# Layer 1's experts: a ring of twelve gathered blocks, filled in attention's last two turns

### What is the reference?

```python
xn = _layernorm(x, axis=-1)
x = x + _L1_attn_ref(xn, ...) + _L1_ffn_ref(xn, ...)

def _L1_ffn_ref(x, gate_w, wg, wu, wd, sg, su, sd):       # E=8 experts, K=2, I=128
    scores = softmax(einsum('th,eh->te', xf, gate_w))
    topk_w, topk_i = lax.top_k(scores, K)
    topk_w = topk_w / sum(topk_w)
    cw = zeros_like(scores).at[arange(T)[:, None], topk_i].add(topk_w)
    hgated = silu(einsum('th,ehi->eti', xf, wg)) * einsum('th,ehi->eti', xf, wu)
    y = einsum('te,eth->th', cw, einsum('eti,eih->eth', hgated, wd))
    shared = silu(xf @ sg) * (xf @ su) @ sd
    return y + shared
```

### What does the change do?

The ring of gathered blocks of layer 1 grows from eight to twelve; it no longer uses the four blocks in `XN` but four in `sh_dn` and eight in `Y1` and `Y2`. Twelve gathers are issued in the last two turns of attention (eight in the last but one, one at each step, four in the last), where twelve list scatters of the last sequences stood; these twelve scatters come behind attention, followed at once by the fetch of the second part's lists. Then gathers go on with tile 12, and the store of tile j minus 13 follows gather j (before: j minus 7). The wait for the last stored normed rows moves to the first tile of part two. `FY` and `FO` now use semaphores of earlier stages.

```diff
--- before.py
+++ after.py
@@ -26,7 +26,8 @@
 DOUBLED = (5, 8, 11, 12, 13)
 LAG = 3
 RING = 4
-AHEAD1 = 8
+AHEAD1 = 12
+EARLY_GATHERS = 12
 YDEEP = 8
 
 BLOCK = 32
@@ -50,7 +51,7 @@
 UPS = {6 * n - 4: n for n in range(1, 14)}
 FINALS = {NH + 8 + 2 * n: n for n in range(8)}
 EARLY = len(UPS) + 1
-BEHIND = 7
+BEHIND = 7, 13
 MH, MP, MS, TAPS = 4, 64, 64, 4
 PIECES = 3
 I0, I1S, I1 = 512, 256, 128
@@ -402,7 +403,9 @@
     BT = [SG[0][:, :], BT1]
     CT = [SG[1][:, :], CT1]
     WM = HTt[0][:, :, :].rearrange("p i (a t) -> p (i a) t", t=P).rearrange("p (c h) t -> p c h t", h=MH)
-    XG = [XN[v % 2][:, v // 2, :] for v in range(RING)] + [sh_dn[:, v, :] for v in range(AHEAD1 - RING)]
+    XG = ([XN[v % 2][:, v // 2, :] for v in range(RING)],
+          [sh_dn[:, v, :] for v in range(I0 // P)] + [y[u][:, c, :] for y in (Y1, Y2) for u in range(2) for c in range(CH)])
+    assert len(XG[1]) == AHEAD1
     XGT = [xT[u][:, :, 0:P] for u in range(2)]
     sh_flat = sh_gu[:, :, :].rearrange("p k n -> p (k n)")
     SE0 = sh_flat[:, RING * D:RING * D + I0]
@@ -540,8 +543,8 @@
     A["y"] = [[ev(f"a_y{u}{k}", 0, 16) for k in range(TOPK)] for u in range(2)]
     s_fill = sem("attention_fill")
     s_hmask = sem("head_mask")
-    FY = [ev(f"fin_y{u}", 0, 16) for u in range(4)]
-    FO = [ev(f"fin_out{k}", 1, 16, "sync") for k in range(2)]
+    FY = [ev(f"a_y{u // 2}{u % 2}", 0, 16, None, NSEQ // 2) for u in range(4)]
+    FO = [ev(f"norm_stored{k}", 1, 16, None, NSEQ // len(XN0) + NSEQ // 2) for k in range(2)]
     FC = ev("fin_done")
     FCH = Chain(pair_chain, 1, 2 * NSEQ)
 
@@ -837,7 +840,7 @@
             x["xt"].wait(eng, j, ring)
             col = list_column(j) if l == 0 else j
             x["got"][j % ring].mark(eng.indirect_dma_start(
-                XG[j % ring], None, xn_rows[l], bass.IndirectOffsetOnAxis(slot_tok[:, col:col + 1], 0)))
+                XG[l][j % ring], None, xn_rows[l], bass.IndirectOffsetOnAxis(slot_tok[:, col:col + 1], 0)))
 
         def store_tile(l, j):
 
@@ -850,11 +853,11 @@
         eng.wait_ge(s_slots, 1)
         for v in range(len(XN0)):
             N[0]["stored"][v].wait(eng, NSEQ // len(XN0) - 1)
-        for j in range(NJ + BEHIND):
+        for j in range(NJ + BEHIND[0]):
             if j < NJ:
                 gather_tile(0, j)
-            if BEHIND <= j < NJ + BEHIND - 1:
-                store_tile(0, j - BEHIND)
+            if BEHIND[0] <= j < NJ + BEHIND[0] - 1:
+                store_tile(0, j - BEHIND[0])
         eng.wait_ge(s_sp, 3 + 2 * PIECES)
         EX[0]["dn"].wait(eng, NJ - 1)
         decay_factors(of(0), range(PIECES))
@@ -886,26 +889,30 @@
                 if m is not None and step < 3:
                     list_tokens(1, m, part * 3 + step, 6)
                 if b and not a:
-                    if step < 2:
-                        list_tokens(1, NSEQ // 2 - 2, 2 + step, 4)
-                    elif step >= 4:
-                        list_tokens(1, NSEQ // 2 - 1, step - 4, 4)
+                    if step == 0:
+                        eng.wait_ge(s_slots, 2)
+                        for u in range(2):
+                            N[1]["stored"][u].wait(eng, SPLIT // 2 - 1)
+                        A["comb"].wait(eng, NSEQ - 1)
+                    gather_tile(1, step)
+                if d and not b and step < 4:
+                    gather_tile(1, 8 + step)
             if a and a.n == SPLIT + 2:
                 fetch_lists(1)
         static(NSEQ, 4, attention)
 
-        eng.wait_ge(s_slots, 2)
-        for u in range(2):
-            N[1]["stored"][u].wait(eng, NSEQ // 2 - 1)
-        for j in range(N1 + BEHIND):
-            if j == AHEAD1:
-                fetch_lists(2)
+        list_tokens(1, NSEQ // 2 - 2, 1, 2)
+        list_tokens(1, NSEQ // 2 - 1, 0, 1)
+        fetch_lists(2)
+        for j in range(EARLY_GATHERS, N1 + BEHIND[1]):
             if j == NH:
                 eng.wait_ge(s_slots, 3)
+                for u in range(2):
+                    N[1]["stored"][u].wait(eng, NSEQ // 2 - 1)
             if j < N1:
                 gather_tile(1, j)
-            if j >= BEHIND:
-                store_tile(1, j - BEHIND)
+            if j >= BEHIND[1]:
+                store_tile(1, j - BEHIND[1])
 
 
     @block.scalar
@@ -2132,7 +2139,7 @@
                     A["add"].wait(eng, NSEQ - 1)
                 b = bank[4 + l * r.u]
                 for k in range(KD):
-                    ins = eng.transpose(b[:, k * P:(k + 1) * P], XG[r.n % ring][:, k * P:(k + 1) * P], ident[:, :])
+                    ins = eng.transpose(b[:, k * P:(k + 1) * P], XG[l][r.n % ring][:, k * P:(k + 1) * P], ident[:, :])
                 x["xt"].mark(ins)
 
 
```

### What does the profiler show before the change?

One profiled execution on the slowest core, in us unless ns is written; L12 is line 12 of the kernel. 1 busy time (PEld: TensorE's weight loads), 2 busy tenths in 40 slices (PEclk: granted clock), 3 DMA queues, 4 the chain that ended last, 5 costly groups with the idle time before them and its releaser, 6 DMA issues.

```text
span 1399.4 us, 30128 instructions
## 1 busy us (share of the span) xinstructions
PE 1317.0 (94%) x10684; PEld 1035.5 (74%) x10684; DVE 912.8 (65%) x3115; ACT 511.4 (37%) x1096; POOL 653.5 (47%) x801
## 2 busy tenths in 40 slices
PE   6999999999999999899999889999998988999985
PEld 5888889888888888666766556666665657888875
DVE  4666535555555555499998788888888863333356
ACT  2222122222222222333343356565555544444431
POOL 2456323333333332455554144545444464777772
PEclk9999999999999999999999999999999999999998
DMA  9951941111111114600000111010101001233367
GB/s 340 214 58 32 88 103 50 50 47 46 47 46 50 50 46 156 189 1 0 0 0 0 53 40 45 27 47 25 47 25 32 10 2 54 98 103 103 128 228 239
DMA packets 77446, 102.05 MB, mean 73 GB/s; under 512 B 13021, under 2 KB 65260, under 8 KB 77312
## 3 DMA queue, kind: packets, MB, share of 16 engines
q1 hardware_dynamic: 59200, 62.35, 17.8%
q0 software_dynamic: 18112, 37.93, 8.4%
HBM read 64.26 MB, written 35.98 MB: 72 GB/s over the span
## 4 chain that ended last, share of the span: by engine, by line
PE 77%; DVE 10%; issue 6%; POOL 5%; DMA 2%; ACT 1%; SPq 0%; DVEq 0%; POOLq 0%
PE score L1891 44%; PE mixed L1891 17%; PE side L1891 10%; DVE score L1731 4%; PE side L2135 2%; POOL y_rows L847 1%; PE side L1901 1%; POOL lists L777 1%; PE mixed L2345 1%; DVE ARENA L1739 1%; DMA XN<-xn_rows,slot_tok 1%; DVE WGU L1731 1%; POOL ARENA L812 1%; DVE X L1848 1%; POOL XN L839 1%
## 5 line engine op out<-in xcount | busy, mean ns | idle before, releaser
L839 POOL DMA_INDIRECT XN<-xn_rows,slot_tok x106 | 108.2, 1020 | 217.9 <-PE side L2135 191.9
L1731 DVE CUSTOM_DVE_ANT_0 score<-score,future_b 128x128 f32<-128x128 f32 (+1 forms) x512 | 167.6, 389 | 42.0 <-PE score L1891 41.5
L847 POOL DMA_INDIRECT y_rows<-sh_gu,slot_row x144 | 144.8, 1006 | 87.0 <-ACT sh_gu L1040 49.4
L875 POOL TENSOR_SCALAR_AFFINE_SELECT ARENA<-ARENA 128x256 f32<-128x256 f32 x256 | 102.6, 424 | 156.5 <-ACT ARENA L1080 156.0
L1891 PE MATMUL score<-xT,HT 128*128 128x128 f32 x912 | 167.0, 275 | 0.0
L1080 ACT ACTIVATE ARENA<-score 128x768 f32<-128x768 f32 x128 | 103.9, 812 | 133.5 <-PE score L1891 133.2
L1891 PE MATMUL score<-ARENA 32*128 32x256 f32 (+1 forms) x2048 | 126.6, 353 | 24.5 <-DVE WGU L1731 13.3
L777 POOL DMA_INDIRECT lists<-token_no,w_in x128 | 125.2, 978 | 34.8 <-issue 30.4
L1891 PEld LDWEIGHTS score<-xT,HT 128*128 128x128 f32 x912 | 133.9, 192 | 0.0
L812 POOL TENSOR_TENSOR ARENA<-tri_le,DT 128x1024 bf16<-128x1024 bf16 x48 | 90.2, 1893 | 89.0 <-PE mixed L1891 35.8
L1040 ACT ACTIVATE sh_gu<-mixed 128x256 f32<-128x256 f32 x144 | 55.2, 383 | 207.4 <-PE mixed L1891 207.3
(11 more groups left out here) (309 smaller groups left out, 2814.0 us busy)
## 6 DMA issues: line engine op xcount, KB each, us to landing
WGU<-in_gu SPq DMA_DIRECT2D x8, 1024.0 KB, 13.5
WGU<-y_rows SPq DMA_DIRECT2D x32, 256.0 KB, 3.0
ARENA<-y_rows SPq DMA_DIRECT2D x32, 256.0 KB, 4.0
xn_rows<-XN SPq DMA_DIRECT2D x24, 256.0 KB, 3.4
X<-in_u SPq DMA_DIRECT2D x16, 256.0 KB, 5.8
ARENA<-in_dn SPq DMA_DIRECT2D x8, 512.0 KB
x_parked<-X SPq DMA_DIRECT2D x4, 1024.0 KB
X<-x_parked SPq DMA_DIRECT2D x4, 1024.0 KB
```

The costliest lines, as they stand in the source:

```text
L839: x["got"][j % ring].mark(eng.indirect_dma_start(XG[j % ring], None, xn_rows[l], bass.IndirectOffsetOnAxis(slot_tok[:, col:col + 1], 0)))
L847: x["out"][j % YRING[l]].mark(eng.indirect_dma_start(y_rows[g], bass.IndirectOffsetOnAxis(slot_row[:, col:col + 1], 0), yo(l, j), None))
L875: ins = eng.affine_select(out=m, in_=m, compare_op=ALU.is_ge, fill=0.0, base=0, pattern=[[0, 2], [1, P]], channel_multiplier=-1)
L1731: ins = eng.tensor_tensor_reduce(s, s, future, -1.0, BIG, ALU.add, ALU.min, NM[:, c, j, at:at + 1])
```

### How long did it take before?

| what | value |
|---|---|
| time, median of 3 (lowest to highest) | 1400.25 us (1396.36 to 1402.04) |
| span of the profiled execution | 1399.4 us |
| busy over the span: PE, PEld, DVE, ACT, POOL | 94%, 74%, 65%, 37%, 47% |
| last two attention turns, experts, end | about 1128 to 1157, 1158 to 1384, to 1399 us |
| 1220 to 1240 us (experts) | PE 19.62, PEld 17.63, DVE 7.17, ACT 7.89 us busy, POOL 15.20 us in 16 instructions |
| 1340 to 1360 us (experts and `finish`) | PE 17.75, PEld 15.86, DVE 11.77, ACT 7.48 us busy, POOL 15.00 us in 16 instructions |
| 1380 to 1399 us (end) | PE 7.70, DVE 13.64 us busy |
| POOL, idle before the last two mask steps of attention | 2.34 and 1.15 us, for ACT |
| last gather, last store issued | 1362.47, 1379.33 us |

### Did it help?

The edit hardly moved the run time (-0.35%).

The changed kernel takes 1395.66 us (median of 20 executions, 1392.76 to 1403.57), the kernel before 1401.32 us (median of 20, 1395.95 to 1407.46): ratio 0.9965, 95% interval 0.9954 to 0.9977. A second comparison on another occasion gave 0.9977 (0.9959 to 0.9996). The change is faster, by 3 to 5 us.

What follows compares the result with a forecast made beforehand. It took POOL's indirect DMAs (1.28 us each) and PE as nearly full in the experts. Gains of 5 to 6 us there and 1 to 2 before them made about 7.5 us: 1392.5 us, range 1386 to 1400.

Steps and rivals of the forecast that it cites:

- faster by over 0.5%: Whole kernel: the outcome given the highest chance, 0.55.
- within 0.5%: Whole kernel: time within 0.5% of the kernel before, chance 0.39.
- PE would keep 14.7 us per group: Experts, eight groups behind the first: 14.7 us each instead of 15.5 at POOL's pace, 8 x 0.8 = 6.4 us.
- the forecast had priced 7.2: Experts: PE's visible price of POOL's pace, 7.2 us of waiting for gathered blocks.
- 3 us between the last scatter's issue and the fetch: Behind attention: scatters end at 1172.6, some 3 us of landing put the fetch at 1176 instead of 1180.6.
- the lists 4 us earlier: Start of the experts: second lists, for which DVE waited 3.1 us, arrive about 4 us earlier.
- 2 us saved in the first group: First group of the experts, where the lists came late: about 2 us gained.
- the store of tile 54, which the first `finish` needs, 4 to 5 us earlier: POOL's queue in the experts: store 54 only 4 to 5 us earlier, so not all of the gain arrives.
- the groups with `finish` stay as they are: Late experts: groups with `finish` (17.2 us where it joins) and the end of 15 to 20 us unchanged.
- store 54 would cap the gain: First `finish`: it needs store 54, only 4 to 5 us earlier, so experts gain 5 to 6 us.
- strongest way to slower: Last-turn gathers delay PE's masks; landing wait and late stores push the first `finish` back: about 1407 us; slower by over 0.5%: 0.06.
- one DMA at each step instead of two: Attention: twelve DMAs replace twelve but evenly; POOL idled 3.5 us before the last masks; 1 to 2 us gained.

### Why was the prediction right in the time and wrong in a step of it?

The prediction was 1392.5 us from 1400.25, 7.5 us less, range 1386 to 1400; measured were 1395.66 us against 1401.32, 5.7 us less by the medians and 4.9 by the ratio of 0.9965. Direction and range hold; the gain was sized a third to a half too large, and more than twice too large by the second comparison (3.3 us). The likeliest outcome was said to be "faster by over 0.5%" (0.55); the ratio of 0.9965 is in the next one, within 0.5% (0.39). That the time came near is in part luck: one term was larger than forecast, and two that were counted as gains or as nothing were losses.

In what follows a group is six turns of TensorE (PE), from the up product of one shared expert to that of the next; PE takes one tile of 128 list entries per turn. POOL (GpSimd) issues all gathers of tiles and all stores of result rows in one fixed order. Store 54 is the last one of part one (tiles 0 to 54), and the first `finish`, with which VectorE adds the result rows, needs it. Stretches are counted from the start of attention's last turn but one, the last point at which both kernels have executed the same instructions.

**What pays: PE no longer waits for gathered blocks.** It was forecast that with twelve blocks in hand PE would keep 14.7 us per group of six turns instead of 15.5, worth 6.4 us over eight groups. Two profiles of each kernel show 116.3 and 116.3 us (14.5 per group) instead of 124.1 and 124.6: 8 us. Before, PE's weight loads waited 9.0 and 8.1 us in all for gathered blocks; the forecast had priced 7.2, the blocks in one of the two buffers; in the changed kernel no such wait is left. That PE no longer waits for these blocks is the main cause of the measured outcome. It is the ring and POOL's lead, not the gathers inside attention: with the ring of twelve alone, all gathers behind attention, PE ran the same stretch at 14.5 us per group and the kernel had the ratio 0.9948 to before (0.9923 to 0.9972). With a ring of eight, eight early gathers and stores 9 tiles behind, the stretch took 119.7 us.

**What failed: the landing of the last scatter was mis-sized.** The twelve list scatters were moved behind attention, and the fetch of the second lists, straight behind them, must wait until the last has landed. The forecast put 3 us between the last scatter's issue and the fetch, and from that the lists 4 us earlier, 2 us saved in the first group, and the store of tile 54, which the first `finish` needs, 4 to 5 us earlier. Measured were waits of 7.8 and 9.4 us in two profiles of the changed kernel, ahead of everything that POOL had still to do. So the fetch went out 57.2 and 57.5 us after the start of attention's last turn but one, against 55.8 and 57.2 before, the first group took 18.8 and 20.4 us instead of 16.9 and 18.5, and store 54 went out at 201.5 and 201.9 us, against 197.2 and 200.6 before: later, not earlier.

**A second slip: what stands between the fetch and store 54.** The forecast made store 54 as much earlier as the fetch. But with the stores 13 tiles behind the gathers instead of 7, POOL issues 110 DMAs between the two instead of 107, and three more at 1.28 us are 3.8 us. Even a fetch 4 to 5 us earlier would by this estimate have left store 54 only about 1 us earlier. The stretch from fetch to store 54 measured 144.4 us in both profiles of the changed kernel and 141.4 and 143.4 before.

**Where the gain went: the first `finish`.** It was said that the groups with `finish` stay as they are, and that store 54 would cap the gain. The second half came true with the late store: PE had gained 8 us in the groups ahead, VectorE waited 4.2 and 3.7 us for the rows, and the group took 22.4 and 21.6 us instead of 17.2. The forecast had named this as its strongest way to slower (the landing wait and the stores thirteen tiles late push the first `finish` back); it came true, but cost 4.4 to 5.2 us, less than the ring gave. That the store binds is shown by taking the other loss away alone: with the steps on the second lists six turns later, the first group fell to 14.1 us, the group at the first `finish` grew to 25.3, and the ratio was 0.9970 (0.9952 to 0.9989), where it had been. With the fetch moved behind some gathers and stores as well, so that POOL never waited for a landing, the store went out at 195.2 us, the ratio became 0.9933 (0.9913 to 0.9954), and the median was 3.5 us below that of the kernel with the steps alone moved. That last kernel keeps the early fill, so the early fill as such does no harm that the timed runs show; the fetch straight behind its own scatters does. Three gathers put between the scatters and the fetch were not enough: POOL still waited 6.6 us behind them, and store 54 stayed at 202.5 us.

The Trainium skill bears on this step: "DMA: Bandwidth & Descriptors", section "Anatomy of one DMA — SWDGE (gpsimd) path", gives a DMA issued by GpSimd a fixed cost of about 2 us, most of it the completion, and says that this can be surprisingly long where the target is HBM. The traces agree with the warning and not with the 2 us: the twelve scatters behind attention took 5.8 us (median) from issue to landing, and it was 8.7 us from the start of the last one to the fetch that awaited it. Both numbers are of the first profile of the changed kernel.

**Attention: nothing.** It was forecast that one DMA at each step instead of two would save 1 to 2 us in attention's last two turns. From their start to the first shared up product of the experts it took 46.1 and 47.5 us before and 47.2 and 45.9 us changed. Pairs with the same pattern of the granted clock (0.83, 0.87 and 0.96 in three stretches of 10 us: 47.5 and 47.2; 0.83 in one: 46.1 and 45.9) differ by 0.2 to 0.3 us. So the idle time of POOL there cost PE 0.3 us at most.

**What stays open.** From the start of attention's last turn but one to the end, two profiles each average 276.3 us before and 275.1 changed, 1.2 us apart; the medians of the timed runs differ by 3 to 6 us. Ahead of that point both execute the same instructions, and the profiles there spread by 4.5 us for the kernel before and by 3.8 for the changed one. The sum of the explained terms (-8 in the eight groups, +1.9 in the first, +4.8 at the first `finish`, 0 in attention) is a gain of 1.3 us, below what the first comparison timed (the interval is 3.2 to 6.4 us) and at the small end of the second (0.6 to 5.8), and no run here closes the rest. Nor is it settled why the fetch waits 7 to 10 us for the landing.

### What carries over to other kernels?

When DMAs are moved behind one another in an in-order queue, price the wait for a landing that now stands between them by a row of the same kind of DMA, and ask what else in the queue stands behind that wait: here 66 gathers and 78 stores did, not just the fetch. When stores are moved further behind gathers, count the DMAs ahead of the store that matters. A faster consumer brings a later wait forward; the store that the next phase needs first should be timed from its place in the queue before a gain upstream is counted. And before two single profiles are subtracted, compare them at the last point where their programs are the same.

### What did the runs show of the hardware?

- The same kernel's profiles differ by how often the granted clock falls. In the kernel before, attention's last two turns with the clock at 0.83 in one stretch of 10 us took 46.1 us, and 47.5 with 0.83, 0.87 and 0.96 in three. In the changed kernel a product of eight matmuls that takes 1.06 us at full clock took 2.04 us right after PE's hole of 5.66 us at the first `finish`, in a stretch of 20 us whose granted clock was 0.83 (1.00 in the stretch ahead). The Trainium skill, "TensorE: Matmul & The Clock Gate", section "Part 1: The HAM clock gate", has two levels, 1.2 and 2.4 GHz, and the lower one for an idle array; the trace agrees by that ratio of nearly two.
- Indirect scatters of list entries landed late and unevenly: POOL waited 6.6 to 9.8 us for the last of twelve in the six profiles in which the fetch followed them closely (6.6 with three gathers in between, 7.8 to 9.8 without).
- The time ahead of the changed stretch is not quiet: in two profiles of the changed kernel it was 1120.3 and 1124.0 us, in two of before 1124.8 and 1120.3.
